# A hybrid convolution and attention kernel: the sampled values and their products take the layout of the keys

## The edit

The value half of every table and sample is laid out as corner by channel (k d), as the key half already is, and no longer as channel by corner (d k). The value products of a unit are laid out as sample, corner, channel, and not as group, channel, sample, corner; so one instruction writes all 1,152 of them, where before there was one instruction for each of the four groups. VectorE no longer makes the fourth group (its `part` steps go), and GpSimd waits for the weights themselves. The value sums read the products with channel ahead of tap and corner, at a step of eight elements, and the corner matmuls of unit 5 read eight contiguous elements at a time instead of every fourth.

```diff
@@ tables and samples
         def table_part(i, part):
-            if i % 2:
-                return tabv[:, i // 2, part, :, KEYS:SLOT].rearrange("p s (d k) -> p s d k", k=4)
-            return tabv[:, i // 2, part, :, 0:KEYS].rearrange("p s (k d) -> p s k d", k=4)
+            return tabv[:, i // 2, part, :, i % 2 * KEYS:(i % 2 + 1) * KEYS].rearrange("p s (k d) -> p s k d", k=4)
         def corners(i):
-            return ps[:, TB[i], :].rearrange("p (k s d) -> p s d k" if i % 2 else "p (k s d) -> p s k d", k=4, s=B * G)
+            return ps[:, TB[i], :].rearrange("p (k s d) -> p s k d", k=4, s=B * G)
         def table_rest(i):
-            return rest[:, i * BANK:(i + 1) * BANK].rearrange("p (s a c) -> p s a c", s=B * G, a=HC if i % 2 else 4)
+            return rest[:, i * BANK:(i + 1) * BANK].rearrange("p (s a c) -> p s a c", s=B * G, a=4)
@@ products
-        def values_product(engine, u, groups=range(G)):
-            w = half_of(w4p[:], u % 2).rearrange("p (g s n) -> p g s n", g=G, s=K2)
-            for g in groups:
-                ins = engine.tensor_tensor(
-                    out=prod_v[u % 2].rearrange("p (g d s n) -> p g d s n", g=G, d=HC, s=K2)[:, g],
-                    in0=samples(u, 1).rearrange("p (g s) (d n) -> p g d s n", g=G, n=4)[:, g],
-                    in1=w[:, g].unsqueeze(1).broadcast_to([P, HC, K2, 4]), op=ALU.mult)
-            return ins
+        def values_product(engine, u):
+            return engine.tensor_tensor(
+                out=prod_v[u % 2].rearrange("p (m n d) -> p m n d", n=4, d=HC),
+                in0=samples(u, 1).rearrange("p m (n d) -> p m n d", n=4),
+                in1=half_of(w4p[:], u % 2).rearrange("p (m n) -> p m n", n=4).unsqueeze(3).broadcast_to([P, J, 4, HC]),
+                op=ALU.mult)
@@ GpSimd
             for u in range(T - 2):
-                pool_e.wait_ge(v1.sem, v1[f"part{u}"])
-                values_product(nc.gpsimd, u, range(G - 1)).then_inc(s_pv, 1)
+                pool_e.wait_ge(v1.sem, v1[f"w4p{u}"])
+                values_product(nc.gpsimd, u).then_inc(s_pv, 1)
...
-            values_product(nc.gpsimd, T - 2, range(G - 1)).then_inc(s_pv, 1)
+            values_product(nc.gpsimd, T - 2).then_inc(s_pv, 1)
@@ VectorE, in each unit
-            def value_part(u):
-                dve.wait_ge(v1.sem, v1[f"w4p{u}"])
-                values_product(nv, u, range(G - 1, G)).then_inc(v1.sem, v1.step(f"part{u}"))
...
             def value_sums(u):
                 b, h = u // NH, u % NH
-                nv.reduce_sum(tokhb(att[:])[:, h, b, :], prod_v[u % 2].rearrange("p (n k) -> p n k", k=4 * K2), axis=AX.X)\
+                nv.reduce_sum(tokhb(att[:])[:, h, b, :].rearrange("p (g d) -> p g d", g=G),
+                              prod_v[u % 2].rearrange("p (g k d) -> p g d k", g=G, d=HC), axis=AX.X)\
                     .then_inc(v1.sem, v1.step(f"mixed{u}"))
...
                     weights(u - 2)
-                    value_part(u - 2)
@@ VectorE, the last units
-                dve.wait_ge(s_pw, 1)
-                values_product(nv, L - 1, range(G - 1, G)).then_inc(v1.sem, v1.step(f"part{L - 1}"))
...
                 dve.wait_ge(s_pv, L)
-                dve.wait_ge(v1.sem, v1[f"part{L - 1}"])
                 value_sums(L - 1)
...
-                nv.reduce_sum(tokhb(att[:])[:, h, b, :], corner_sums.rearrange("p (n s) -> p n s", s=K2), axis=AX.X)\
+                nv.reduce_sum(tokhb(att[:])[:, h, b, :].rearrange("p (g d) -> p g d", g=G),
+                              corner_sums.rearrange("p (g s d) -> p g d s", g=G, d=HC), axis=AX.X)\
@@ TensorE, corners of unit 5
-                    ins = mm(corner_sums, ident, prod_v[u % 2].rearrange("p (m k) -> p k m", k=4)[:, k], start=k == 0, stop=k == 3)
+                    ins = mm(corner_sums, ident, prod_v[u % 2].rearrange("p (m k d) -> p k m d", k=4, d=HC)[:, k], start=k == 0, stop=k == 3)
```

More of the change, by code:

```diff
@@ L307, in unit_steps @@
             if u >= 2:
-                names += [f"w4p{u - 2}", f"part{u - 2}"]
+                names += [f"w4p{u - 2}"]
             if u >= 1:
@@ L318, in hybrid @@
         v1 = Steps(sem("vector_units"), " ".join(n for u in range(T) for n in unit_steps(u))
-                   + f" logit{L - 1} peak{L - 1} keys{L} dots{L} mixed{L - 2} wdots{L} logit{L} peak{L} shift{L} part{L - 1} inv0 w4p{L} values{L} psum{L} inv1 mixed{L - 1} att0 mixed{L} att1")
+                   + f" logit{L - 1} peak{L - 1} keys{L} dots{L} mixed{L - 2} wdots{L} logit{L} peak{L} shift{L} inv0 w4p{L} values{L} psum{L} inv1 mixed{L - 1} att0 mixed{L} att1")
         t1 = Steps(sem("tensor_corner_sums"), f"corners{L - 2}")
```

## The computation

```python
B, H, W, C = (4, 16, 16, 32)
G, HC, K = 4, C // 4, 3
K2 = K * K
...
def deform_sample(img, offset, mask, dilation, pad):
    ...
    out = gather(y0, x0) * (1 - wy_) * (1 - wx_) + gather(y0, x0 + 1) * (1 - wy_) * wx_ \
        + gather(y0 + 1, x0) * wy_ * (1 - wx_) + gather(y0 + 1, x0 + 1) * wy_ * wx_
    return out * mask[:, None]
```

## Where the time went without the edit

| what | before |
|---|---|
| time, median of 3 runs | 210.98 us (209.59 to 213.14) |
| profiled execution, its own time | 210.59 us |
| span of that execution in the trace | 208.8 us |
| TensorE busy | 181.3 us (87%) |
| VectorE busy | 152.4 us (73%) |
| ScalarE busy | 98.1 us (47%) |
| GpSimd busy | 39.2 us (19%) |
| TensorE in the chain that ended last | 65% |
| VectorE in the chain that ended last | 18% |

### Its profile

The page is one execution under the profiler, slowest core; times in us unless marked ns, Lnnn a source line. Parts: engine busy times, 40 slices in busy tenths (PEclk is TensorE's granted clock), DMA queues, the critical chain, the costliest instruction groups (busy, mean ns, idle before and its releaser), DMA issues.

```text
span 208.8 us, 6984 instructions
## 1 busy us (share of the span) xinstructions
PE 181.3 (87%) x3052; PEld 132.1 (63%) x3052; DVE 152.4 (73%) x340; ACT 98.1 (47%) x242; POOL 39.2 (19%) x57
## 2 busy tenths in 40 slices
PE   7899989979898999975798898598499969978994
PEld 2677759979897989722345683254146827655872
DVE  2789997989999999869785266784848757647201
ACT  3743998679876867610204250300948610016200
POOL 5971000031440440440101103042000000120000
PEclk9999999999999999999999999969855899999999
DMA  6830346635743610000053130001200082000000
GB/s 182 301 116 2 66 179 184 188 130 191 207 135 123 199 33 6 5 0 5 13 172 102 39 101 0 0 5 38 75 13 3 5 180 38 3 0 3 0 3 25
DMA packets 9203, 16.03 MB, mean 77 GB/s; under 512 B 2536, under 2 KB 3912, under 8 KB 9044
## 3 DMA queue, kind: packets, MB, share of 16 engines
q1 hardware_dynamic: 9028, 15.28, 24.9%
q10 hardware_dynamic: 144, 0.30, 0.4%
HBM read 15.15 MB, written 0.42 MB: 75 GB/s over the span
## 4 chain that ended last, share of the span: by engine, by line
PE 65%; DVE 18%; ACT 6%; issue 4%; POOL 2%; DMA 2%; POOLq 1%; DVEq 0%
PE ps L1555 63%; POOL rstd L588 2%; DMA cst<-in_cst 2%; ACT arena L651 2%; DVE att L1134 1%; DVE stu_fq L1458 1%; ACT onehot L853 1%; DVE arena L460 1%; ACT table L651 1%; ACT arena L874 1%; DVE onehot L1084 1%; DVE arena L1539 1%; DVE arena L1064 1%; DVE table L1070 1%; POOLq L99 1%
## 5 line engine op out<-in xcount | busy, mean ns | idle before, releaser
L1555 PE MATMUL ps<-table,onehot 128*128 128x64 bf16 x1728 | 51.9, 193 | 3.3 <-issue 2.3
L1555 PEld LDWEIGHTS ps<-table,onehot 128*128 128x128 bf16 x1728 | 51.0, 98 | 4.5 <-issue 4.2
L1555 PE MATMUL ps<-spare 128*128 128x512 bf16 x113 | 33.5, 424 | 7.5 <-DVE rexp L1374 2.3
L735 ACT ACTIVATE arena<-ps 128x512 f32<-128x512 f32 (+1 forms) x40 | 21.4, 553 | 12.0 <-PE ps L1555 11.9
L460 POOL TENSOR_TENSOR arena<-arena,w4p 128x288 f32<-128x288 f32 x21 | 16.2, 800 | 55.2 <-DVE arena L460 55.1
L1555 PEld LDWEIGHTS ps<-spare 128*128 128x128 bf16 x113 | 10.5, 108 | 22.8 <-issue 5.4
L1555 PE MATMUL ps<-arena 128*32 128x66 f32 (+6 forms) x388 | 22.2, 279 | 0.2 <-DVE arena L1335 0.2
L651 ACT ACTIVATE arena<-ps 128x512 f32<-128x512 f32 (+4 forms) x17 | 7.3, 465 | 31.0 <-PE ps L1555 25.5
L1555 PEld LDWEIGHTS ps<-arena 128*32 128x32 f32 (+3 forms) x388 | 18.4, 148 | 4.3 <-issue 1.6
L588 POOL TENSOR_TENSOR rstd<-lvar,cst 128x4 f32<-128x4 f32 (+1 forms) x7 | 7.8, 1109 | 68.0 <-DVE lvar L953 56.5
L1084 DVE TENSOR_SCALAR onehot<-indexb,cst 128x2304 bf16<-128x2304 bf16 (+1 forms) x24 | 17.7, 771 | 0.0
(11 more groups left out here) (281 smaller groups left out, 308.9 us busy)
## 6 DMA issues: line engine op xcount, KB each, us to landing
indexb<-index_rows SPq DMA_DIRECT2D x20, 288.0 KB, 3.4
stu_fq<-index_rows SPq DMA_DIRECT2D x8, 288.0 KB, 3.5
arena<-in_toep SPq DMA_DIRECT2D x2, 514.0 KB, 5.9
l<-in_l SPq DMA_DIRECT2D x1, 646.5 KB
stu_fq<-in_stu SPq DMA_DIRECT2D x1, 560.0 KB, 3.9
onehot<-in_l3w SPq DMA_DIRECT2D x1, 512.0 KB
table<-stu_mixed SPq DMA_DIRECT2D x4, 128.0 KB, 2.2
l<-in_l SPq DMA_DIRECT2D x1, 384.0 KB, 6.8
```

The costliest lines, as they stand in the source:

```text
L735: nc.scalar.activation(gv[:, b % 2, :, at:at + count, :], ps[:, SB[n % len(SB)], 0:count * SLOT].rearrange("p (s a d) -> p a s d", s=count ...
L1555: return nc.tensor.matmul(out_ap, lhsT, rhs, start=start, stop=stop)
```

## Forecast, written ahead of the run

VectorE was taken to set the pace before 87 us, with TensorE close behind. Savings of 1.9 us (loop), 1.5 us (corner sum) and 0.4 us (tail) summed to 3.8 us, giving 207.2 us, 8 times in 10 between 204.8 and 210.6.

## On the chip

The edit cost 1.6% of the run time.

| what | before | after |
|---|---|---|
| median of 4 runs each | 211.63 us | 215.19 us |
| ratio, 95% interval | | 1.0164 (1.0106 to 1.0221) |
| profiled execution / its span | 210.59 / 208.8 us | 213.71 / 211.7 us |
| VectorE busy | 152.4 us | 156.6 us |

A forecast was written before the change was run, and what follows sets the result against it.

The forecast's parts named there:

- the way in which it might fail: Value sums stepping 32 bytes: VectorE pays 1.7 times, 0.9 us seven times, 6.2 us, 213.4 us; one chance in ten.
- The value sums were taken to cost what they did: VectorE's value sums, in the loop and tail: no cost entered for the new reading order, 1.34 us each.
- The central case: The whole kernel: 3.8 us saved, 207.2 us, with nothing put down for the value sums' new step.
- Dropping VectorE's quarter of the products: Sampling units before 87 us: frees 0.38 us in each of six, 2.3 us; TensorE lets through perhaps 1.9.
- GpSimd was to take the quarter over at no cost: Every unit: GpSimd makes VectorE's quarter of the value product in its 5.3 us of idle time, costing nothing.
- The corner sum: TensorE's chain from 87.13 us: eight passes fall from 0.52 to 0.31 us each; next step 1.5 us earlier.
- The last unit's products as one instruction, with the quarter ahead gone: Tail: four products, 1.57 us, become one of about 1.35 us and the quarter ahead goes; 0.4 us together.
- What follows was to shift with it: Everything behind the three savings: moves earlier with their sum of 3.8 us.

## Review

### Why the prediction was wrong

The changed kernel took 215.19 us instead of 211.63; 207.2 us had been forecast. The main cause is the step at which VectorE now reads the value products, eight elements (32 bytes) from one to the next. Each value sum went from 1.34 us to 2.18 to 2.28 us, seven times. With that reading order alone undone the changed kernel took 209.42 us, 0.9869 of the kernel before; with it alone put into the kernel before, that took 217.25 us, 1.0218 of it. A fall of TensorE's clock in the last units is the second cause, with 1.1 us shown. The prediction had named the first as the way in which it might fail, with one chance in ten and 213.4 us (seven times 0.9 us are 6.3, not the 6.2 it added); it took place.

- **The value sums were taken to cost what they did: this step failed.** The central case put nothing down for their new reading order, without a row of VectorE at such a step. TensorE's own stepped passes in the trace before (0.52 us against some 0.3) were evidence for the other side, and it deserved far more than one in ten. With steps of 8, 16 and 32 bytes the sum took 1.34, 2.14 to 2.28 and 2.18 to 2.28 us. The Trainium skill, "SBUF — State Buffer" (Specifications), has lines of 16 bytes that need two hits for the full rate; these three times agree with it.
- **Dropping VectorE's quarter of the products was to free 0.38 us a unit, of which TensorE would let 1.9 us through in all.** The quarter went, but the sum's 0.9 us is more than it: the period of a unit grew from 7.64 to 8.07 us. The term was also mis-sized. With contiguous sums five units took 37.23 us instead of 37.83, 0.6 us less, and nothing of it reached the last units: VectorE then waited 1.81 us for the samples of the last unit, which TensorE makes, and began on them 44.01 us behind its second unit, where it was 43.99 before. The kernel before had waited 0.69 us at that place, so TensorE, not VectorE, set when the last units began.
- **GpSimd was to take the quarter over at no cost.** In most units it did: its whole product took 2.20 us, less than the three quarters did (2.31), and it still idles 5.9 us. In the last units it did not. The earlier end of the corner sum put VectorE's multiplication of the key sums beside the product: begun at 91.18 us, it took 1.18 us instead of 0.30 and ended 0.17 us after GpSimd (92.36 against 92.19). With the product in four instructions it took 0.32, and a later subtraction 0.57 instead of 0.20. The Trainium skill, "SBUF — State Buffer" (Terms), names a port pair that these two engines hold by turns for a whole instruction; the trace agrees with a wait of 0.9 us.
- **The corner sum was to fall to 0.31 us a pass, and the next step to come 1.5 us earlier.** This was right in mechanism: eight passes took 2.21 us instead of 4.30, 0.28 each, and the step behind them came 1.7 us earlier than the loop's delay would have had it. The held multiplication gave back 0.9 of that.
- **The last unit's products as one instruction, with the quarter ahead gone, were to give 0.4 us.** The one instruction took 1.36 us instead of 1.57 in four. From the logits to the first tail sum the trace gained 0.3 us.
- **What follows was to shift with it.** It did not. TensorE stood idle for 2.22 us after the faster corner sum, where it was 1.43 us before, and the granted clock was 0.50, that is 1.2 GHz, from 95 to 104 us. With that gap filled the clock fell later, behind 2.25 us of idle TensorE beside the longer value sum, where it was 1.54 us before. The stretch from the last normalisation to the convolution took 1.1 us longer, about half of it because the kernel's own filler matmuls ran longer. With TensorE kept occupied in all these gaps the clock stayed at 1.00 and that stretch went back from 5.67 to 4.55 us, with the sums as slow as ever. That kernel took 212.71 us, 1.0040 (0.9990 to 1.0090) of the kernel before: 2.5 us less than the change, of which the traces show 1.1 us and the rest stays open. With contiguous sums the clock fell for a while too but was back at 1.00 in time, and the stretch took 4.56 us.

### What to carry to other kernels

A layout that saves instructions for the writer can be paid for by its readers: ask of each instruction that reads the tile how many bytes lie between one element and the next, and if no row shows that engine at that step, measure it before counting on it. Work taken from a busy engine is worth only what the next engine lets through: here 0.6 of 2.3 us in the loop, and nothing by its end. A step that ends earlier can run into another engine's long instruction, or leave TensorE idle long enough for its clock to fall, so follow a gain to the end of the chain.

### What the runs showed of the hardware

- VectorE's fp32 reduction from SBUF took 0.8 ns more an element ((2.28 - 1.34) us over 1,152) with neighbours in reading order 16 bytes apart; 32 bytes cost no more, and 8 bytes nothing. Steps between 8 and 16 bytes were not run. TensorE's fp32 passes at 16 bytes took 0.52 us for 288 columns, and 0.28 us with eight contiguous at a time.
- GpSimd was faster with one instruction in the order of its input: 1,152 elements in 2.20 us, against 864 in three instructions in 2.31 us before, and 1,152 in four in 2.62 us.
- VectorE's reductions (one operand) kept their 1.35 us beside a GpSimd product, while an operation of two operands begun beside it lasted until that product's instruction had ended (1.18 and 1.24 us instead of 0.30). Bf16 one-hots were longer too beside four shorter ones (1.24 us instead of 0.81).
